# One product of 129 columns for both key products, and the diagonal blocks gathered ahead of one transpose

**Trace summary.** The page is one execution under the profiler, slowest core; times in us unless marked ns, Lnnn a source line. Parts: engine busy times, 40 slices in busy tenths (PEclk is TensorE's granted clock), DMA queues, the critical chain, the costliest instruction groups (busy, mean ns, idle before and its releaser), DMA issues.

```text
span 354.1 us, 8174 instructions
## 1 busy us (share of the span) xinstructions
PE 255.6 (72%) x2214; PEld 235.8 (67%) x2215; DVE 262.5 (74%) x1024; ACT 207.9 (59%) x735; POOL 176.1 (50%) x249
## 2 busy tenths in 40 slices
PE   1306269499766414899999988833999999999970
PEld 0105158499755313799988888723999998989960
DVE  6999997457899990037899999987407787878770
ACT  1136675268799924245778767655216776767720
POOL 8946663391128400004487788888302545445451
PEclk9855555589999955579999999965558999999995
DMA  7440000000000240000011361131240333333310
GB/s 212 88 136 1 0 0 2 0 1 3 0 2 1 60 178 2 2 2 0 3 48 47 113 232 49 61 107 68 83 108 9 105 99 100 83 94 94 96 34 0
DMA packets 15861, 20.57 MB, mean 58 GB/s; under 512 B 3264, under 2 KB 13764, under 8 KB 15568
## 3 DMA queue, kind: packets, MB, share of 16 engines
q1 hardware_dynamic: 13040, 13.77, 13.3%
q0 software_dynamic: 2784, 6.37, 5.1%
HBM read 12.56 MB, written 8.01 MB: 58 GB/s over the span
## 4 chain that ended last, share of the span: by engine, by line
DVE 46%; PE 29%; issue 10%; ACT 6%; DVEq 4%; DMA 2%; SPq 1%; POOL 0%; ACTq 0%
DVE h_all L851 7%; PE bank L1464 4%; DVE h_all L1205 4%; DVE work L979 3%; DVE work L983 3%; DVE h_all L1233 2%; DVE work L965 2%; PE bank L1541 2%; PE bank L1338 2%; PE bank L1339 2%; PE bank L1303 2%; DVE ring L1024 2%; PE bank L1423 2%; PE bank L1551 2%; DMA x_all<-x 2%
## 5 line engine op out<-in xcount | busy, mean ns | idle before, releaser
L572 POOL DMA_INDIRECT out<-h_all,vb_all x39 | 38.1, 978 | 56.2 <-DVE h_all L1226 54.6
L1551 PE MATMUL bank<-m_all,h_all 128*128 x312 | 42.9, 281 | 2.4 <-issue 0.8
L1541 PE MATMUL bank<-vb_all,rk_all 128*128 128x128 f32 x312 | 42.9, 283 | 0.2 <-ACT vb_all L795 0.2
L1551 PEld LDWEIGHTS bank<-m_all,h_all 128*128 128x128 f32 x312 | 38.7, 195 | 4.3 <-issue 4.1
L1541 PEld LDWEIGHTS bank<-vb_all,rk_all 128*128 128x128 f32 x312 | 39.6, 200 | 0.6 <-ACT vb_all L795 0.6
L1205 DVE TENSOR_SCALAR h_all<-bank,c 128x128 f32<-128x128 f32 x78 | 23.9, 347 | 17.9 <-PE bank L1541 11.5
L555 POOL DMA_INDIRECT bucket<-work,slot_i x32 | 31.7, 991 | 7.6 <-issue 5.8
L790 ACT ACTIVATE rk_all<-rkT_all,ln_g_sb 128x512 f32 x39 | 28.0, 724 | 8.3 <-issue 8.3
L538 POOL TENSOR_TENSOR ring<-ring,mods 128x256 f32<-128x256 f32 x16 | 11.6, 723 | 40.8 <-DVE ring L1024 40.8
L801 ACT ACTIVATE h_all<-bank,c 128x128 f32<-128x128 f32 x78 | 24.3, 365 | 7.2 <-issue 3.8
L1007 DVE TENSOR_TENSOR ring<-vb_all,bank 128x256 f32<-128x256 f32 x16 | 6.6, 413 | 26.0 <-PE bank L1423 25.8
(11 more groups left out here) (252 smaller groups left out, 922.9 us busy)
## 6 DMA issues: line engine op xcount, KB each, us to landing
vb_all<-bucket SPq DMA_DIRECT2D x39, 130.0 KB, 2.1
x_all<-x SPq DMA_DIRECT2D x8, 256.0 KB, 5.4
rkT_all<-w_t SPq DMA_DIRECT2D x1, 2048.0 KB, 7.7
m_all<-w_t SPq DMA_DIRECT2D x1, 2048.0 KB, 9.1
bucket<-blank SPq DMA_DIRECT2D x1, 1040.0 KB, 5.0
out<-h_all,vb_all POOLq DMA_INDIRECT x39, 2.3
bucket<-work,slot_i POOLq DMA_INDIRECT x32, 2.6
h_all<-b SPq DMA_DIRECT2D x1, 512.0 KB, 3.8
```

The costliest lines, as they stand in the source:

```text
L572: pool.indirect_dma_start(out=out_rows, out_offset=bass.IndirectOffsetOnAxis(ap=tile_rows[u][:, COL_ID:COL_ID + 1].bitcast(U32), axis=0), ...
L1541: ins = pe.matmul(bank[2 + 2 * half + u % 2][:, at * P:(at + 1) * P], w1_tile[:, u % 4, c * P:(c + 1) * P], zT[u % 2], start=True, stop=True)
L1551: ins = pe.matmul(bank[6 + u % 2][:, 0:D], hidT[u % 2][:, c * P:(c + 1) * P], w2_rows[:, c * D:][:, bass.ds(e, D)], start=(c == 0), stop=( ...
```

**Starting point.**

| what | value |
|---|---|
| median of 3 runs | 355.82 us (354.6 to 356.14) |
| the profiled execution, its own time | 355.91 us |
| its span in the trace | 354.1 us |
| PE busy | 255.6 us, 72% |
| DVE busy | 262.5 us, 74% |
| ACT busy | 207.9 us, 59% |
| POOL busy | 176.1 us, 50% |
| chain that ended last | DVE 46%, PE 29%, issue 10%, ACT 6% |
| GpSimd's clearing of `y_all` (L511) | 3.5 us |

**Task.**

```python
wk = jnp.pad(rk[:, :-1], ((0, 0), (1, 0), (0, 0), (0, 0)))
...
M = jnp.einsum('bhnid,bhnjd->bhnij', wk_beta, wk) * L_mask
M = jnp.where(strict_lower, M, jnp.float32(0.0))
A = solve_triangular(eye + M, jnp.broadcast_to(eye, M.shape), lower=True)
...
attn = jnp.einsum('bhid,bhjd->bhij', rk_i, wk_i) * L_i
attn = jnp.where(lower, attn, jnp.float32(0.0))
```

**Patch.** Both key products of a tile become one: `wkT` stands still, and 129 columns of `rkT_all`, from the first of `wkT` to the last of `rkT`, move through it. Columns 0 to 127 of the result are the product with `wk`, columns 1 to 128 that with `rk`, and VectorE reads them so. GpSimd copies the diagonal blocks of chunks 0 to 13 into `y_cmp` in four parts while the stage runs, with its clearing of `y_all` between the second and the third; VectorE copies those of the last two chunks. Then one transpose on all 128 partitions replaces the four on 32 partitions each.

```diff
+        LAST_DIAG = NCH - 2
...
+            def diagonal_blocks(part, chunks):
+
+                pool.wait_ge(s_m, chunks.stop)
+                ts = slice(2 * chunks.start, 2 * chunks.stop)
+                for q in range(NQ):
+                    pool.tensor_copy(y_cmp[quad(q), ts, :], m_all[quad(q), ts, quad(q)]).then_inc(s_mdiag, 1)
+                    pool.wait_ge(s_mdiag, NQ * part + q + 1)
+
             pool.wait_ge(s_rke, NCH)
+            diagonal_blocks(0, range(0, 4))
+            diagonal_blocks(1, range(4, 8))
             pool.wait_ge(s_rkTp, NG)
             pool.memset(y_all[:], 0.0).then_inc(s_yzero, 1)
+            diagonal_blocks(2, range(8, 12))
+            diagonal_blocks(3, range(12, LAST_DIAG))
             pool.wait_ge(s_pc, NCH)
             pool.memset(x64_t[0:Q, :, Q:64], 0.0).then_inc(s_yzero, 1)
...
                 at = attnT_all[:, 2 * n:2 * n + 2, :]
-                dve.tensor_tensor(at, at, gram[:, :, P:2 * P], ALU.mult)
+                dve.tensor_tensor(at, at, gram[:, :, 1:P + 1], ALU.mult)
...
             dve.wait_ge(s_m, NCH)
+            ts = slice(2 * LAST_DIAG, NT)
             for q in range(NQ):
-                dve.transpose(m_blk[quad(q), :, :], m_all[quad(q), :, quad(q)].rearrange("p t j -> p j t"))
+                ins = dve.tensor_copy(y_cmp[quad(q), ts, :], m_all[quad(q), ts, quad(q)])
+            link(ins)
+            dve.wait_ge(s_mdiag, 4 * NQ)
+            dve.transpose(m_blk, y_cmp[:].rearrange("p t j -> p j t"))
             link(dve.memset(x_blk, 0.0))
...
                 for b in range(B):
-                    pe.matmul(bank[6 + q][:, 2 * P * b:2 * P * b + P], wkT(n, b), wkT(n, b), start=True, stop=True)
-                    ins = pe.matmul(bank[6 + q][:, 2 * P * b + P:2 * P * (b + 1)], wkT(n, b), rkT(n, b), start=True,
-                                    stop=True)
+                    ins = pe.matmul(bank[6 + q][:, 2 * P * b:2 * P * b + P + 1], wkT(n, b),
+                                    rkT_all[:, b, n * P:(n + 1) * P + 1], start=True, stop=True)
                 ins.then_inc(s_pd, 1)
```

More of the change, by code:

```diff
@@ L264, in build @@
         s_l = sem("decay_matrices")
+        s_mdiag = sem("diagonal_blocks_of_m_gathered")
         s_kd = sem("reT_and_scaled_wk_done")
```

**Outcome.** Run time went down by 2.4%.

The changed kernel took 346.45 us (median of 4 runs, 345.66 to 347.23) against 355.39 us before (354.6 to 356.14): ratio 0.9755, 95% interval 0.9721 to 0.9789. That is 8.9 us less.

What follows compares the result with a forecast made beforehand. TensorE was taken to bound the key-product stage, then ScalarE, with VectorE's transposes alone on the path behind it. 355.8 - 3.7 (stage) - 5.1 (transposes) + 0.2 (waiting) = 347.2 us, range 343.5 to 350.0.

Steps and rivals of the forecast that it cites:

- TensorE sets the pace of the stage: Key-product stage, 68.7 to 93.7 us: TensorE has no gap in the 1.34 us chunk; halving its key product gains 3.7 us.
- The next limit is ScalarE: Key-product stage after the change: ScalarE's four exponentials fill 1.14 us of a chunk and bound the new pace.
- both of its readings: ScalarE's limit per chunk: 1.34 - 0.20 = 1.14 us, or 1.14 + 0.94 us plus hand-overs for two chunks, about 1.1 us.
- Four transposes of 1.94 us become one of 2.0 us and four copies of 0.15 us: Behind the last key product: VectorE's 7.8 us of transposes become 2.7 us, a gain of 5.1 us.
- GpSimd's gathers fit beside the stage: Key-product stage: they fit if a copy of 256 elements costs under 0.5 us, with the 3.5 us clearing of y_all among them.
- The 0.2 us allowed for waiting: GpSimd's gathers beside the key-product stage: 0.2 us of waiting added to the forecast time.
- The rest can follow: Behind the stage: ScalarE waits 5.8 us for the inverse blocks, so the 5.1 us gain fits with 0.7 us to spare.
- TensorE might keep 2.4 GHz through its shorter gap: TensorE's idle time ahead of the joins: keeping the clock would gain the joins some 4 us more; one in eight.
- The slower case: Key-product stage at 1.8 us a chunk, GpSimd's copies holding the transpose back 5 us: about 359 us; slower 0.04.

**Why the prediction was right.**

The change was forecast at 347.2 us, in a range of 343.5 to 350.0, and took 346.45 us, 8.9 us less than before. The main cause is that both parts of the change shorten work that everything behind it waits for: TensorE's key products, which set the pace of their stage, and VectorE's transposes, which stand alone between the stage and the elimination. With the one product of 129 columns alone, on the kernel before, the time fell by 3.5 us (351.4 against 354.86 us); with the gathers and the one transpose alone by 5.4 us (349.46 us). In the traces they are worth 3.9 us (the stage of the products ends at 89.81 in place of 93.74 us) and 4.7 us (8.07 us from there to the next clearing became 3.38 us), 8.6 us together, as forecast. That the sum is met so well is luck in part: 3.7 us were forecast for the first and 4.9 us for the second, and the two misses of 0.2 us cancel.

- **TensorE sets the pace of the stage, and halving its key product gives 3.7 us.** Right. TensorE had no gap, VectorE 0.40 and ScalarE 0.20 us of each 1.34 us. The pace became 1.14 us, and the stage 3.9 us shorter. Some of the last 0.2 us may be the clock's, not the product's: it rose to 2.4 GHz at 71.9 us in the changed kernel and at 72.3 us with the product of 129 columns alone, where the stage ended 0.2 us later, at 90.01 us.
- **The next limit is ScalarE, whose four exponentials fill 1.14 us, tied to VectorE by two buffers, about 1.1 us a chunk.** The length was right, the mechanism only half of it, and that both of its readings gave 1.14 us was chance. Four exponentials that wait for nothing take 1.035 us, not 1.14 us, so ScalarE alone wasn't the limit. The cycle through the two buffers is real: ScalarE starts a chunk, VectorE ends it, and ScalarE starts the next but one 2.28 us behind its first start. But a second cycle, through TensorE's order, takes 3.43 us for three chunks, so both allow 1.14 us. It was missed because TensorE's own work (about 0.9 us a chunk, 1.34 less the half of 0.9) says nothing of what stands behind what: the differences that ScalarE wants are issued behind a key product that waits for VectorE. Giving ScalarE a third buffer left the pace at 1.14 us, issuing the differences one chunk earlier did too, and both together brought 1.035 us.
- **Four transposes of 1.94 us become one of 2.0 us and four copies of 0.15 us, 5.1 us gained.** The transpose was right: 1.96 us for 128 partitions. The copies were mis-sized: 0.22 us each, and one of them 0.52 us, 1.22 us in all where 0.6 us were counted. The gain was 4.7 us.
- **GpSimd's gathers fit beside the stage.** Right: a copy of 256 elements per partition took 0.39 us, the last gather ended at 89.25 us, ahead of VectorE's own copies at 89.81 us, and VectorE never waited for one. The 0.2 us allowed for waiting came in another form, one copy of VectorE that took 0.52 us.
- **The rest can follow, with ScalarE's wait of 5.8 us for the inverse blocks shrinking to 0.7 us.** Right: it shrank to 1.2 us, and the 8.6 us gained at the clearing are still 8.6 us at the first step of the recurrence.
- **TensorE might keep 2.4 GHz through its shorter gap, one chance in eight.** It did not. Its gap ahead of the joins fell from 8.6 to 4.0 us, and the clock still fell to 1.2 GHz inside it, at 119.7 us, with 1.2 us left. The Trainium skill (TensorE: Matmul & The Clock Gate, What's actually happening) has the clock follow how busy the engine was of late; that agrees with the fall.
- **The slower case, a stage at 1.2 GHz throughout with gathers of 1 us each.** Neither part came: the clock rose 4.4 us into the stage before and 3.2 us into it after, so that its mean over the stage was 0.91 and 0.92 of full speed, and the gathers took 0.28 to 0.40 us.

What the forecast did not have is the spread that the clock's rise in the recurrence adds: 1.6 us in the rest of the span over seven traces, larger than the error of the forecast time (0.75 us). The four runs of the changed kernel lie 1.6 us apart, and thirteen later runs of the kernel before 4.8 us (351.4 to 356.19), so the time alone can't show that the sum was right to 0.75 us; the traces can.

**What to carry to other kernels.**

When a loop over engines with few buffers loses its busiest engine as the limit, the next pace is the longest cycle of waits per chunk that it spans, and cycles that pass through an engine's program order count as much as those through buffers; where two have the same length (here 2.28 us for two and 3.43 us for three), loosening either alone shows nothing, and both together brought 1.035 us a chunk in place of 1.14. A transpose of VectorE that fills one quarter of the partitions costs as much as one that fills them all (here 1.94 and 1.96 us for 1024 elements of a partition), so gathering small blocks ahead, on an engine with time to spare, and transposing once is worth it even with the copies on the path. And a gain of a microsecond or two that lies ahead of a place where TensorE's clock rises is to be judged by milestones in the trace, not by the time of the launch.

**What the runs showed of the hardware.**

**One long copy.** VectorE's four copies of 128 elements on 32 partitions take 0.22 us each with GpSimd idle, as when the gathers and the one transpose stood alone. There GpSimd's clearing of 32 x 1024 elements (0.94 us, from 92.75 us) was over before the first copy started at 93.94 us, and the four took 0.91 us. In the changed kernel GpSimd's timeline has the clearing from 89.31 to 90.25 us:

```profile
86.10 3.15 POOL L516 COPY y_cmp<-m_all 32x256 f32<-32x256 f32 x8
89.31 0.94 POOL L527 MEMSET sel_x<- 32x1024 f32 x1
```

and VectorE's first copy, which starts inside it, lasts until 90.33 us:

```profile
89.81 0.52 DVE L980 COPY y_cmp<-m_all 32x128 f32<-32x128 f32 x1
90.34 0.45 DVE L980 COPY y_cmp<-m_all 32x128 f32<-32x128 f32 x2
```

Three variants of the changed kernel show it too. With the decay differences issued one chunk earlier the clearing ran from 90.06 to 91.00 us and a copy from 90.54 to 91.09; with three slots for ScalarE's second exponentials 89.46 to 90.40 and 90.03 to 90.48; with both 88.70 to 89.64 and the third copy from 88.73 to 89.72 us. In all four the copy ends 0.08 or 0.09 us behind the clearing, whenever it started, while products that read PSUM beside GpSimd's longer clearing kept their 0.42 us. The Trainium skill (SBUF — State Buffer, Who interferes with whom) says that VectorE shares a pair of ports with GpSimd, that a VectorE copy can need it, and that whoever comes second waits for the whole instruction of the other. The four traces agree. No run moved the clearing behind the copies, which would be the direct test; by these rows it would save 0.3 us in the changed kernel.

**The moment at which the clock rises.** In the joins TensorE runs at 1.2 GHz with gaps, and in the recurrence behind them the clock rises. The delay of this rise behind the first `v_new` (VectorE's first product in a step of the recurrence), the time from the first to the second `v_new`, and what the launch still takes from there (span less start of the first `v_new`), in the seven traces (the kernels are before, changed, each part of the change alone on the kernel before, and the three variants just named):

| kernel | clock rises after, us | first to second `v_new`, us | rest of the span, us |
|---|---|---|---|
| changed | 3.6 | 5.75 | 203.9 |
| three slots | 4.1 | 5.99 | 204.1 |
| gathers and one transpose alone | 4.8 | 6.30 | 204.4 |
| differences ahead | 5.2 | 6.46 | 205.1 |
| both together | 5.8 | 6.66 | 205.6 |
| product of 129 columns alone | 5.9 | 6.70 | 205.3 |
| before | 6.4 | 6.94 | 205.5 |

The code from there on is the same in all seven. The later the clock rises, the longer the step to the second `v_new`, in every row, by 1.2 us from end to end. The fourteen steps behind it agree within 0.03 us in all seven traces, and what is left of the spread lies behind the last `v_new` (126.2 to 127.1 us), where the clock falls and rises once more; the rest as a whole goes from 203.9 to 205.6 us, nearly in the same order. This accounts for a distance of 10.2 us between the two profiled executions where 8.6 us were gained ahead of the recurrence; that of the changed kernel is the shortest of its four runs and that of the kernel before lies 0.5 us above the median, so their distance is larger than the 8.9 us between the medians. That the clock also makes up the differences between the runs of one kernel is likely but not shown, as only one run of each has a trace; of thirteen later runs of the kernel before, the two shortest (351.4 and 351.51 us against 354.06 to 356.19) had the highest mean granted clock, 0.827 against 0.814 to 0.820. The Trainium skill (TensorE: Matmul & The Clock Gate, What's actually happening) calls the window in which the chip looks at the engine's activity free-running and the warm-up variable from run to run; the table agrees with that, and the order of its rows isn't explained by the kernels.
